# Vision tower in one launch: key and query transposes in turns, a split handed over in parts, FFN steps placed anew

## Chip, cores and metric

One core of one Trainium2 chip. The metric is the device time of one execution in microseconds (us), the median of several runs.

## What is computed

A tokenizer (three patch levels, gathered along Hilbert curves, then one fused projection), an attention layer, and a transformer block with a dense MLP and a mixture of four experts of which each token uses two. 16 images, 256 tokens each, 192 channels, 12 heads of 16. Cut to what the change touches:

```python
h = tokens(x)                                   # (16, 256, 192)
h = h + attn(layernorm(h))                      # phase 0: qkv, softmax, residual, norm
z = layernorm(h)
qkv = ln(z) @ in_w.T + in_b                     # phase 1: attention in the block
x = z + softmax(q k^T / 4) v @ out_w.T + out_b
x = x + gelu(x @ mlp_w1 + b) @ mlp_w2 + b       # dense MLP, hidden 768
xm = ln(x); top-2 gates of xm @ gate_w.T
for e in range(4): x += comb[e] * (gelu(xm @ exp_w1[e] + b) @ exp_w2[e] + b)
```

## The kernel before, in words

`prepare_and_tokenize` splits the weights into high and low parts and writes the tokens to memory. `tower` then works on pairs of images (512 tokens), eight pairs. Its loop (`pipeline`) is software-pipelined: a turn computes both attentions of pair i and, woven between them, the MLP and experts of pair i-1. Ahead of the loop stands one attention with no FFN beside it (here called the opening pass), then seven turns, then the last pair's FFN alone. Every engine has its own program; they meet by semaphores.

**Attention.** A turn has two phases, a = 0 and a = 1, each with two token blocks, b = 0 and b = 1 (one image each). In `prepare` TensorE makes queries, keys and values (L1370 to L1374), then transposes the keys and the queries in three groups each (L1411); ScalarE copies the keys and one half of the queries out of PSUM (L926, L933), VectorE the other half (L1154). `maximum` multiplies queries by keys for six pairs of heads (L1427), and VectorE takes row maxima (L1161). Before the first pair, TensorE waits until all three query groups have been copied. The maxima, negated, are transposed and added by a DMA to the query tile; `score` (L1449) then gives shifted scores, ScalarE their exponentials (L947), `pv` the products with the values (L1466), and `context` transposes the result back (L1477). For block 1 the maxima and the scores of block 0 alternate.

**FFN.** Its work is a list of steps (`ffn_steps`). There are 30 tiles, 6 for the dense MLP and 24 for the experts: a step ("tile", c, d) does the up product of tile c (`up`, L1492 to L1496, five matmuls for each of two halves, the products of high and low parts) and the down product of tile d = c - 2 (`down`, L1510), with a gelu on ScalarE (L963) between. A step ("split", s, b) transposes the input of block b (s = 2 for the MLP, s = 3 for the experts; L1381, L1383); ScalarE writes the high parts (`ffn_hi`: xh at L899, then xch twice, L900 and L901) and VectorE the low parts (`ffn_lo`: xl at L1137, xcl at L1138). The first tile after a split waits for xcl, the last of these. "sum", "stats" and "norm" (VectorE) form the second norm, "gate" the gates, "expert" (L1242) adds a bank of products to the output.

**The order.** The table `BESIDE` says at which point of a turn how many of the FFN steps are done: "start" to "parts" at the start of a phase, "heads0"/"heads1" within `prepare` just before the transposes of block 0/1, "ready" behind those of block 0, "max0" behind each maxima pair of block 0, "next" behind the transposes of block 1, "both" before the second maxima pair of block 1 is followed by scores, "mid" between the exponentials of block 0 and of block 1, "end" behind the phase, "chain1" and "chain2" in phase 1 around the two layer norms that VectorE computes between the phases, "proj" and "over" around the output projection. A point counts for every engine: each does its own part of the step there, in its own order. On ScalarE a filled "mid" costs two table loads, as exponential and gelu need different tables (L879).

**PSUM.** Five banks form a ring. `Ring` gives each product (split, up, qk, k, q, max, score and so on), in TensorE's order, the bank that comes free first by a count; the product waits for the copies out of the bank's last product. So a new order gives new banks too.

## Time and profile before

| | us |
|---|---|
| median of 3 runs (lowest, highest) | 1533.11 (1532.68, 1535.27) |
| the profiled execution, its own time | 1535.31 |
| its span, first to last instruction | 1533.5 |
| TensorE busy with matmuls / weight loads | 1344.9 / 1161.4 |
| VectorE busy | 817.6 |
| ScalarE busy | 789.9 |
| mean granted TensorE clock | 0.959 of full |

A matmul's span on TensorE overlaps the next one's, so that rows in a timeline start closer to each other than they last; the distance of two starts is the cost of one. In square brackets stand the idle time of the engine before a row and the instruction that ended it. The turn looked at is the third of the loop, from 561.06 to 735.34 us.

### The profile page before, as it was taken

To read this page: it belongs to the slowest core of one execution; us is meant where nothing else is said; L and a number is where in the kernel's file an instruction comes from. 1 tells how busy PE (TensorE), PEld (TensorE's weight loads), DVE (VectorE), ACT (ScalarE), POOL (GpSimd) and SP (SyncE) were. 2 spreads that over 40 slices of the span, in tenths; PEclk is the share of its full clock that TensorE was granted. 3 is DMA by queue.
4 is the path that set the end of the run, shared out by engine and by line. 5 is a ranking of instruction groups with operands and counts; after the bars stand their busy time and mean duration, and the time that the engine had idled before them with its cause. 6 is when DMAs were issued, how large, how long until landed. Compare 5 with 4: busy or idle time off the path is not lost.

```text
span 1533.5 us, 28384 instructions
## 1 busy us (share of the span) xinstructions
PE 1344.9 (88%) x9664; PEld 1161.4 (76%) x9664; DVE 817.6 (53%) x2380; ACT 789.9 (52%) x1640; POOL 101.6 (7%) x117
## 2 busy tenths in 40 slices
PE   6965788999899988999899988999899988999889
PEld 3662668796878878796878878796878868796889
DVE  6656636564465636565474646465564645455421
ACT  3634554646464654646454553746455553746332
POOL 7420000000000000000000000000000000000000
PEclk7988898999999999999999999999999999999889
DMA  5630000000000000000000000000000000000000
GB/s 136 142 134 2 1 12 12 2 7 13 7 13 6 2 19 12 2 6 13 8 13 6 2 19 2 12 6 13 8 12 7 2 19 1 13 6 3 16 1 11
DMA packets 25470, 27.69 MB, mean 18 GB/s; under 512 B 3537, under 2 KB 22898, under 8 KB 25173
## 3 DMA queue, kind: packets, MB, share of 16 engines
q1 hardware_dynamic: 23206, 22.64, 5.1%
q0 software_dynamic: 1568, 2.36, 0.7%
q8 instruction: 94, 1.54, 0.4%
q14 instruction: 76, 0.61, 0.1%
q10 hardware_dynamic: 526, 0.54, 0.1%
HBM read 18.44 MB, written 6.68 MB: 16 GB/s over the span
## 4 chain that ended last, share of the span: by engine, by line
PE 61%; DVE 15%; ACT 8%; issue 7%; DMA 1%; DVEq 0%; SPq 0%; ACTq 0%; POOL 0%; PEldq 0%
PE mlp_bank L1510 17%; PE ring L1449 5%; PE ring L1427 5%; PE ring L1492 4%; DVE mx L1161 4%; PE ring L1493 3%; PE ring L1494 3%; PE ring L1495 3%; PE ring L1496 3%; PE ring L1411 3%; PE ctx_bank L1466 3%; ACT keep_prob L947 2%; ACT L879 2%; PE ring L1370 1%; PE ring L1371 1%
## 5 line engine op out<-in xcount | busy, mean ns | idle before, releaser
L963 ACT ACTIVATE gel<-ring,keep_b 128x256 f32<-128x256 f32 x480 | 201.1, 470 | 357.9 <-PE ring L1496 357.6
L1510 PE MATMUL mlp_bank<-keep_w,gel 128*128 128x192 f32 x1920 | 356.0, 330 | 0.0
L1510 PEld LDWEIGHTS mlp_bank<-keep_w,gel 128*128 128x128 f32 x1920 | 319.6, 193 | 0.0
L1161 DVE TENSOR_REDUCE mx<-ring 128x2 f32<-128x512 f32 x384 | 241.4, 683 | 79.0 <-PE ring L1427 77.9
L1492 PE MATMUL ring<-xh,keep_w_h 128*128 128x256 f32 x480 | 161.5, 336 | 22.3 <-DVE xcl L1138 20.8
L1427 PE MATMUL ring<-kT,qT 128*128 128x256 f32 x768 | 134.4, 307 | 32.2 <-DVE mx L1161 25.3
L947 ACT ACTIVATE keep_prob<-ring 128x512 f32<-128x512 f32 x256 | 135.4, 626 | 44.3 <-PE ring L1449 42.7
L1427 PEld LDWEIGHTS ring<-kT,qT 128*128 128x128 f32 x768 | 106.2, 194 | 61.4 <-DVE mx L1161 37.1
L1493 PE MATMUL ring<-xl,keep_w_h 128*128 128x256 f32 x480 | 137.3, 286 | 0.0
L1494 PE MATMUL ring<-xh,keep_w_l 128*128 128x256 f32 x480 | 136.7, 285 | 0.0
L1449 PE MATMUL ring<-qT,kT 128*128 128x512 f32 x384 | 129.6, 437 | 7.9 <-ACT keep_prob L947 5.4
L1495 PE MATMUL ring<-xch,keep_w_c 128*128 128x256 f32 x480 | 136.5, 284 | 0.0
L1496 PE MATMUL ring<-xcl,keep_w_c 128*128 128x256 f32 x480 | 136.4, 284 | 0.0
L1242 DVE SCALAR_TENSOR_TENSOR x<-mlp_bank,comb,x 128x192 f32<-128x192 f32 x128 | 47.3, 411 | 161.8 <-PE mlp_bank L1510 154.0
L1492 PEld LDWEIGHTS ring<-xh,keep_w_h 128*128 128x128 f32 x480 | 92.7, 193 | 32.0 <-DVE xcl L1138 24.7
L1449 PEld LDWEIGHTS ring<-qT,kT 128*128 128x128 f32 x384 | 64.6, 188 | 46.8 <-ACT keep_prob L947 16.5
L1493 PEld LDWEIGHTS ring<-xl,keep_w_h 128*128 128x128 f32 x480 | 93.3, 194 | 0.0
L1494 PEld LDWEIGHTS ring<-xh,keep_w_l 128*128 128x128 f32 x480 | 93.2, 194 | 0.0
L1496 PEld LDWEIGHTS ring<-xcl,keep_w_c 128*128 128x128 f32 x480 | 92.9, 194 | 0.0
L1495 PEld LDWEIGHTS ring<-xch,keep_w_c 128*128 128x128 f32 x480 | 92.9, 194 | 0.0
L1466 PE MATMUL ctx_bank<-keep_prob,v 128*32 128x256 f32 x1024 | 68.5, 385 | 25.8 <-DVE cT L1180 25.8
L1154 DVE CAST qT<-ring 64x512 fp32r<-64x512 f32 x96 | 60.7, 677 | 49.5 <-PE ring L1411 48.1
(242 smaller groups left out, 2160.0 us busy)
## 6 DMA issues: line engine op xcount, KB each, us to landing
h<-h_tokens SPq DMA_DIRECT2D x8, 384.0 KB, 3.3
keep_prob<-h_tokens SPq DMA_DIRECT2D x8, 384.0 KB, 3.7
out<-x SPq DMA_DIRECT2D x16, 192.0 KB, 2.0
keep_w<-in_w SPq DMA_DIRECT2D x1, 2880.0 KB, 9.8
h_tokens<-keep_hout SPq DMA_DIRECT2D x14, 192.0 KB, 2.2
raw<-in_w SPq DMA_DIRECT2D x5, 384.0 KB, 3.6
rawc<-in_w SPq DMA_DIRECT2D x10, 192.0 KB, 5.0
qT<-msT SPq DMA_DIRECT2D x64, 12.0 KB
```

The source lines that it names most:

```text
L947: act.activation(prob(n % NPROB), slot(i, name)[:, :].rearrange("p (g n) -> p g n", g=2), ACT.Exp, scale=float(D) ** -0.5).then_inc(read_s ...
L963: ins = act.activation(gel[:, c % NGEL, q], slot(i, name)[:, q * N:(q + 1) * N], ACT.Gelu, bias=keep["b1"][:, m:m + 1])
L1161: dve.tensor_reduce(mx[:, n // HP, n % 2, n % HP // 2 * 2:n % HP // 2 * 2 + 2], slot(i, name)[:, :].rearrange("p (g n) -> p g n", g=2), AX ...
L1427: mm = pe.matmul(slot(i, name)[:, k * N:(k + 1) * N], qT[b][:, 2 * g + k, p, half * P:(half + 1) * P], kT[b][:, 2 * g + k, :], start=True, ...
L1449: pe.matmul(slot(i, name)[:, :].rearrange("p (h n) -> p h n", h=2), kT[b][:, 2 * g + k, kb * P:(kb + 1) * P], qT[b][:, 2 * g + k, :, :], s ...
L1466: mm = pe.matmul(ctx_bank[32 * j:32 * j + 32, c0:c0 + N], v[:, b, kb, 4 * g + j, :], prob((2 * w + j // 2) % NPROB)[:, j % 2, :], start=(k ...
L1492: pe.matmul(o, wh, xh, start=True, stop=False)
L1493: pe.matmul(o, wh, xl, start=False, stop=False)
L1494: pe.matmul(o, wl, xh, start=False, stop=False)
L1495: pe.matmul(o, wc, xch, start=False, stop=False)
L1496: mm = pe.matmul(o, wc, xcl, start=False, stop=True)
L1510: mm = pe.matmul(o[:, k * E:(k + 1) * E], gel[:, c % NGEL, q, k * P:(k + 1) * P], keep["w2"][:, e, m * E:(m + 1) * E], start=False, stop=( ...
```

## The change

It has four parts. (1) TensorE transposes key and query groups in turns (k0, q0, k1, q1, k2, q2), and ScalarE copies them in that order. (2) Maxima pair m < 3 waits for query group m alone. (3) The first tile after a split waits part by part: for xh before its first matmul, for xl before the third, for xch before the fourth, for xcl before the fifth; the second and third matmul change places, and two new semaphore signals say when xh and xl are written. (4) The table `BESIDE` has new counts.

```diff
@@ ring_products @@
     def prepare(a, b):
         return ([("qk", a, b, 0), ("qk", a, b, 1), ("v", a, b)] + [("negmax", a, 0)] * b + beside(f"heads{b}", a, 0)
-                + [(x, a, b, g) for x in "kq" for g in range(3)])
+                + [(x, a, b, g) for g in range(3) for x in "kq"])
@@ BESIDE (two of its eight lines) @@
-    ("start", 0, 2), ("parts", 0, 2), ("heads0", 0, 5), ("ready", 0, 3), ("max0", 0, 1), ("max0", 0, 0),
+    ("start", 0, 2), ("parts", 0, 3), ("heads0", 0, 6), ("ready", 0, 2), ("max0", 0, 0), ("max0", 0, 2),
...
-    ("both", 0, 2), ("mid", 0, 1), ("end", 0, 6), ("start", 1, 0), ("chain1", 1, 4), ("chain2", 1, 4),
+    ("both", 0, 6), ("mid", 0, 4), ("end", 0, 1), ("start", 1, 0), ("chain1", 1, 4), ("chain2", 1, 4),
@@ scalar: ffn_hi, prepare @@
-                act.copy(xh[:, t], slot(i, name)[:, 0:N])
+                act.copy(xh[:, t], slot(i, name)[:, 0:N]).then_inc(S["fhi_copy"], 1)
...
+                if isinstance(i, int) and a == 0:
+                    act.wait_ge(cleared, 2 * b + 2)
                 for g in range(3):
                     name = ("k", a, b, g)
                     act.wait_ge(*full(i, name))
                     act.copy(kT[b][:, 2 * g:2 * g + 2, :], slot(i, name)[:, :].rearrange("p (g n) -> p g n", g=2))\
                        .then_inc(read_sem(i, name), 1)
-                if isinstance(i, int) and a == 0:
-                    act.wait_ge(cleared, 2 * b + 2)
-                for g in range(3):
                     name = ("q", a, b, g)
@@ vector: ffn_lo @@
-                dve.wait_ge(*at(i, "fhi_copy", n))
-                dve.tensor_tensor(xl[:, t], slot(i, name)[:, 0:N], xh[:, t].bitcast(F32), ALU.subtract)
+                dve.wait_ge(*at(i, "fhi_copy", 2 * n + 1))
+                dve.tensor_tensor(xl[:, t], slot(i, name)[:, 0:N], xh[:, t].bitcast(F32), ALU.subtract)\
+                   .then_inc(S["flo_copy"], 1)
@@ tensor: prepare, maximum, up @@
-                for x_, src in (("k", ks), ("q", qs)):
-                    for g in range(3):
+                for g in range(3):
+                    for x_, src in (("k", ks), ("q", qs)):
...
-                if m == 0:
-                    for k in range(3):
-                        pe.wait_ge(*read(i, ("q", a, b, k)))
+                if m < 3:
+                    pe.wait_ge(*read(i, ("q", a, b, m)))
...
-                if m2 == 0 and e < 2:
-                    pe.wait_ge(*read(i, ("split", 2 + e, b)))
+                n = 2 * e + b
                 wait_room(pe, i, name)
                 for q in range(2):
...
+                    new = m2 == 0 and e < 2 and q == 0
+                    if new:
+                        pe.wait_ge(*at(i, "fhi_copy", 2 * n))
                     pe.matmul(o, wh, xh, start=True, stop=False)
+                    pe.matmul(o, wl, xh, start=False, stop=False)
+                    if new:
+                        pe.wait_ge(*at(i, "flo_copy", n))
                     pe.matmul(o, wh, xl, start=False, stop=False)
-                    pe.matmul(o, wl, xh, start=False, stop=False)
+                    if new:
+                        pe.wait_ge(*at(i, "fhi_copy", 2 * n + 1))
                     pe.matmul(o, wc, xch, start=False, stop=False)
+                    if new:
+                        pe.wait_ge(*read(i, ("split", 2 + e, b)))
                     mm = pe.matmul(o, wc, xcl, start=False, stop=True)
```

What the table does, by tiles (T6/4 is up of tile 6 and down of tile 4):

| point, phase | before | now |
|---|---|---|
| parts 0 | T0, T1 | T0, T1, T2/0 |
| heads0 0 | T2/0 T3/1 T4/2 sum, stats | T3/1 T4/2 sum, stats, T5/3, norm of block 0 |
| ready 0 | T5/3, norm, split (3,0) | split (3,0), T6/4 |
| max0 0 | T6/4 - T7/5 sum, stats - T8/6 - norm | - T7/5 sum - stats - T8/6 - norm |
| next 0, both 0 | gate T9/7, then T10/8 expert 2 | both: gate T9/7 T10/8 expert 2 T11/9 T12/10 |
| mid 0, end 0 | T11/9; T12/10 to T16/14 with expert 3 | T13/11 expert 3 T14/12 T15/13; T16/14 |
| ready 1, max0 1 | T24/22; T25/23 behind pair 2 | T24/22 behind pair 0; T25/23 behind pair 2 |
| heads1 1, next 1 | expert 7 T26/24; T27/25 | expert 7 T26/24 T27/25 |
| mid 1, end 1 | nothing; T28/26 | T28/26 expert 8; T29/27 |
| proj 1, over 1 | expert 8 T29/27; down 28, down 29, expert 9 | down 28; down 29, expert 9 |

TensorE's order in phase 0, block 0, from the transposes to the first maxima (L1411 transposes, L1492 and following tile 5 before and tile 6 now, L1381 and L1383 the split (3,0), `kT,qT` the maxima). Before:

```order
L1411 MATMUL ring<-keep_ident,ks 128x128 x8
...
L1411 MATMUL ring<-keep_ident,qs 128x128 x8
...
L1411 MATMUL ring<-keep_ident,qs 128x128 x4
...
L1492 MATMUL ring<-xh,keep_w_h 128x256
...
L1510 MATMUL mlp_bank<-keep_w,gel 128x192 x4
...
L1381 MATMUL ring<-keep_ident,xm 128x128 x2
L1383 MATMUL ring<-keep_ident,xm 64x128 x2
...
L1427 MATMUL ring<-kT,qT 128x256 x4
```

Now:

```order
L1411 MATMUL ring<-keep_ident,ks 128x128 x4
...
L1411 MATMUL ring<-keep_ident,qs 128x128 x4
...
L1381 MATMUL ring<-keep_ident,xm 128x128 x2
L1383 MATMUL ring<-keep_ident,xm 64x128 x2
...
L1493 MATMUL ring<-xh,keep_w_h 128x256
L1494 MATMUL ring<-xh,keep_w_l 128x256
...
L1497 MATMUL ring<-xl,keep_w_h 128x256
...
L1517 MATMUL mlp_bank<-keep_w,gel 128x192 x4
...
L1426 MATMUL ring<-kT,qT 128x256 x8
```

No tile stands between the transposes and the split any more, and the split's first tile follows it with no maxima between.

ScalarE's order in phase 1, between the exponentials of block 0 and those of block 1 (`cT` is the copy for the context, `primer` an operation that makes the table load happen there). Before:

```order
L947 ACTIVATE keep_prob<-ring 128x512
L939 ISA
L940 CAST msT<-ring 24x256
L951 REGISTER_ALU
L952 COPY cT<-ctx_bank 128x256
...
L946 REGISTER_ALU
L947 ACTIVATE keep_prob<-ring 128x512
```

Now:

```order
L939 CAST msT<-ring 24x256
L879 ACT_TABLE_LOAD
L879 ACTIVATE primer<-primer 128x1
...
L951 COPY cT<-ctx_bank 128x256
...
L962 ACTIVATE gel<-ring,keep_b 128x256 x2
L879 ACT_TABLE_LOAD
L879 ACTIVATE primer<-primer 128x1
...
L946 ACTIVATE keep_prob<-ring 128x512 x2
```

Tile 28's gelu and two table loads have come between.

## Rows read from the trace of the kernel before

**Rows 1.** The page: busy time of each engine, share of the span, instructions.

```profile
PE 1344.9 (88%) x9664; PEld 1161.4 (76%) x9664; DVE 817.6 (53%) x2380; ACT 789.9 (52%) x1640; POOL 101.6 (7%) x117
```

**Rows 2.** Busy time by stretch: one turn, then stretches of it; PEclk is the granted clock.

```profile
core 0: us, PE busy (x) PEld busy (x) DVE busy (x) ACT busy (x) POOL busy (x), PEclk, DMA share, GB/s
561.06:735.34 174.28, 157.96 (x1173) 138.54 (x1173) 95.37 (x285) 93.74 (x197) 5.85 (x7) 0.98 0.03 9
...
584.50:587.90 3.40, 1.31 (x9) 1.12 (x10) 1.54 (x5) 1.00 (x3) 1.00 (x1) 1.00 0.02 5
587.90:591.30 3.40, 3.40 (x15) 3.40 (x15) 0.95 (x2) 0.84 (x2) 0.00 (x0) 0.50 0.02 2
...
601.60:605.00 3.40, 3.40 (x13) 3.39 (x13) 3.36 (x8) 0.53 (x2) 0.71 (x1) 0.50 0.00 0
```

**Rows 3.** Timeline of TensorE in that turn, the waits spoken of.

```profile
564.44 0.38 PE L1492 MATMUL ring<-xh,keep_w_h 128*128 128x256 f32 x1 [1.42 <-DVE xcl L1138]
...
585.18 0.43 PE L1381 MATMUL ring<-keep_ident,xm 128*128 128x128 f32 x2 [2.38 <-DVE xm L1119]
...
587.71 0.43 PE L1492 MATMUL ring<-xh,keep_w_h 128*128 128x256 f32 x1 [1.41 <-DVE xcl L1138]
...
600.94 1.89 PE L1427 MATMUL ring<-kT,qT 128*128 128x256 f32 x8 [2.02 <-DVE mx L1161]
...
688.60 0.74 PE L1427 MATMUL ring<-kT,qT 128*128 128x256 f32 x4 [0.67 <-DVE mx L1161]
...
712.62 0.88 PE L1477 MATMUL ring<-keep_ident,cT 128*128 128x128 f32 x6 [0.49 <-ACT cT L952]
```

**Rows 4.** Timeline of TensorE: two FFN steps that follow each other.

```profile
572.26 0.42 PE L1492 MATMUL ring<-xh,keep_w_h 128*128 128x256 f32 x1
...
573.58 1.46 PE L1510 MATMUL mlp_bank<-keep_w,gel 128*128 128x192 f32 x8
574.74 0.41 PE L1492 MATMUL ring<-xh,keep_w_h 128*128 128x256 f32 x1
```

**Rows 5.** Timeline of ScalarE and VectorE: query copies of phase 0, block 0.

```profile
579.57 1.55 ACT L933 CAST qT<-ring 64x512 fp32r<-64x512 f32 x3
...
581.73 1.88 DVE L1154 CAST qT<-ring 64x512 fp32r<-64x512 f32 x3
```

**Rows 6.** Timeline of VectorE and ScalarE: parts of the splits (2,0) and (3,0).

```profile
563.64 0.42 DVE L1137 TENSOR_TENSOR xl<-ring,xh 128x256 fp32r<-128x256 f32 x1 [2.35 <-ACT xch L901]
...
586.51 0.36 ACT L901 CAST xch<-ring 64x256 fp32r<-64x256 f32 x1
...
587.25 0.41 DVE L1138 TENSOR_TENSOR xcl<-ring,xch 64x256 fp32r<-64x256 f32 x1
```

**Rows 7.** Timeline of VectorE: sum of block 1, and the maxima behind its statistics.

```profile
595.92 0.56 DVE L1252 TENSOR_TENSOR x<-mlp_bank,y 128x384 f32<-128x384 f32 x1 [1.12 <-PE mlp_bank L1510]
...
600.20 2.57 DVE L1161 TENSOR_REDUCE mx<-ring 128x2 f32<-128x512 f32 x4
```

**Rows 8.** Timeline between the phases: expert sums 3 and 5, and phase 1's split.

```profile
647.15 0.74 DVE L1242 SCALAR_TENSOR_TENSOR x<-mlp_bank,comb,x 128x192 f32<-128x192 f32 x2 [4.22 <-PE mlp_bank L1510]
...
662.32 0.74 DVE L1242 SCALAR_TENSOR_TENSOR x<-mlp_bank,comb,x 128x192 f32<-128x192 f32 x2 [6.78 <-PE mlp_bank L1510]
...
670.15 0.66 PE L1351 MATMUL ring<-keep_ident,y 128*128 128x128 f32 x4 [0.36 <-DVE y L1103]
```

**Rows 9.** Timeline: contexts and exponentials at "mid", phase 0, then phase 1.

```profile
631.87 1.28 ACT L879 ACT_TABLE_LOAD   x1
...
632.21 0.82 PE L1477 MATMUL ring<-keep_ident,cT 128*128 128x128 f32 x6
...
633.37 1.09 ACT L947 ACTIVATE keep_prob<-ring 128x512 f32<-128x512 f32 x2
...
714.23 1.09 ACT L947 ACTIVATE keep_prob<-ring 128x512 f32<-128x512 f32 x2 [1.67 <-PE ring L1449]
```

**Rows 10.** Timeline of TensorE in the opening pass: waits before maxima.

```profile
100.79 1.19 PE L1427 MATMUL ring<-kT,qT 128*128 128x256 f32 x8 [1.25 <-ACT qT L933]
...
103.34 0.71 PE L1427 MATMUL ring<-kT,qT 128*128 128x256 f32 x4 [0.48 <-DVE mx L1161]
```

More of the change, by code:

```diff
@@ L587 @@
 BESIDE = [
[L588 to L593 removed]
+    ("start", 0, 2), ("parts", 0, 3), ("heads0", 0, 6), ("ready", 0, 2), ("max0", 0, 0), ("max0", 0, 2),
+    ("max0", 0, 1), ("max0", 0, 1), ("max0", 0, 1), ("max0", 0, 0), ("heads1", 0, 1), ("next", 0, 0),
+    ("both", 0, 6), ("mid", 0, 4), ("end", 0, 1), ("start", 1, 0), ("chain1", 1, 4), ("chain2", 1, 4),
+    ("parts", 1, 2), ("heads0", 1, 0), ("ready", 1, 0), ("max0", 1, 1), ("max0", 1, 0), ("max0", 1, 1),
+    ("max0", 1, 0), ("max0", 1, 0), ("max0", 1, 0), ("heads1", 1, 3), ("next", 1, 0), ("both", 1, 0),
+    ("mid", 1, 2), ("end", 1, 1), ("proj", 1, 1), ("over", 1, REST),
 ]
@@ L705, in tower @@
                    ln_out=4, ln4_out=2, y_sum=NBLK, h_beta=1,
-                   res=2, u_copy=1, hi_copy=4, fhi_copy=4, qk_hi=8, neg_hi=4, neg_done=4, pv_done=24,
+                   res=2, u_copy=1, hi_copy=4, fhi_copy=8, flo_copy=4, qk_hi=8, neg_hi=4, neg_done=4, pv_done=24,
                    pair_read=4, third_read=4, rs_done=8,
```

6 lines of the change are left out of this document (1 added, 5 removed).

## The prediction

> **What bounds the kernel.** I read the busy times first: TensorE works 88% of the span, its weight loads beside it, no other engine over 53% [rows 1]. So the end is moved by TensorE's waits and by its clock. A turn of the loop (seven of them) lasts 174.3 us with 158.0 of matmul [rows 2]: some 16 us of waits. Two stretches of 3.40 us in it run at a granted clock of 0.50, the 1.2 GHz level, each right behind waits [rows 2]. The timeline of TensorE in that turn then says where its waits stand [rows 3]: 1.42 us before FFN tile 0, for the last of the split's four parts; 2.38 before the transposes of expert split (3,0), for the normed rows, and 1.41 more before tile 6, for the parts of that split; 2.02 before maxima of the first group, for VectorE; 0.67 for the same in the second phase; 0.49 at a context. The reader is to see that these are four different causes, and the change touches each.
>
> **Price list.** A whole FFN step (ten up matmuls, four down) takes 574.74 - 572.26 = 2.48 us of TensorE, its ten up matmuls 1.32 of them, 0.13 each [rows 4]. The six copies of keys and queries cost ScalarE 0.52 each (1.55 for three), VectorE's three 1.88 [rows 5]; a maximum costs VectorE 0.64 (2.57 for four [rows 7]). No arithmetic is added or taken away; what changes is which wait ends last.
>
> **1. Split handed over in parts.** Before, tile 0 or 6 starts when the last part is written. ScalarE's last copy begins at 586.51, VectorE's last subtraction at 587.25 and the matmul 0.46 later, at 587.71 [rows 3, 6]. That last subtraction is not earlier now, since VectorE still waits for both copies; but four of the first five matmuls are issued ahead of it. Saved: 4 x 0.13 = 0.5 us where the tile really waits. That is tile 0 (1.42 of wait) and tile 6; tiles 3 and 18 come long after their split, there the added waits are free (bounds: 0.1 us lost each, 0 taken). Tile 0: **0.5 per turn**. VectorE comes late there anyway, 2.35 us idle at the turn of the loop [rows 6]; one sum fewer in its tail could give up to 0.4 more, taken as 0.
>
> **2. First phase, first token block.** Before: three FFN steps, key and query transposes, tile 5, wait 2.38, split, four maxima products, wait 1.41, tile 6. Now: tile 5 stands ahead of the transposes, and VectorE does the norm before its query copies, not after. The norm no longer waits behind the 1.88 us of copies [rows 5], so what TensorE waits for after its transposes is the first query copy, which frees the bank of the split. The split starts at 585.18 - 0.5 (part 1) - 1.88 + 0.63 for that copy = 583.4, TensorE is through at 585.18 - 2.38 - 0.5 = 582.3: a wait of 1.1 [rows 3]. Then tile 6 follows directly on its split, with no maxima between: 0.4 for the first copy, 0.8 for the subtractions. Sum 2.3 against 3.8, 1.5; I take **1.2 per turn**, for the one late next is VectorE, whose maxima start some 0.8 us later than before (bounds 0.5 and 2).
>
> **3. The low clock behind it.** 3.40 us at 0.50 cost half, 1.7 us. Before, the two waits together were 3.8 us, and TensorE was busy 1.31 of the 3.40 us from 584.5 [rows 2]; now 2.3 with the transposes among them. Bounds: 0 (it falls all the same) and 1.7. I take 1.7 in four of the seven turns, **6.8 us in all**.
>
> **4. Maxima before the next heads.** Tile 7 and its sum stand one product pair earlier, the statistics chain where it was. VectorE goes from the sum to the next maximum in 600.20 - 595.92 = 4.28 us [rows 7], TensorE runs out of the five banks during it: the 2.02 becomes some 2.3, before the last pair instead of the last two. The second low stretch (601.6 to 605.0) probably stays, but now VectorE's negated maxima end about then too. I take **-0.2 per turn** (bounds -1 and +1.7).
>
> **5. Second token block.** The gate and tile 9 stood between transposes and maxima and covered the copies; they now come after two maxima pairs, with tiles 10 to 12. The maxima no longer wait for all three query groups, only each for its own; still the second pair needs ScalarE's fifth copy. At 0.52 a copy some 0.4 us of that shows: **-0.4 per turn** (bounds 0 and -1.3, the last a wait as in the opening pass, part 8). In the second phase the same happens twice: tile 24 now comes after the first pair, tile 27 ahead of the transposes. The 0.67 wait [rows 3] goes, of which the negated maxima give back half, and the copies of the last block cost about that: 0.
>
> **6. Four tiles leave the stretch that covers the norms.** There, TensorE had eleven tiles, now seven. What VectorE needed them for is the order: expert sum 5 at 662.32 after 6.78 us of idling, then the double norm, and TensorE waits 0.36 at 670.15 [rows 8]. The three tiles behind that sum stay, so the 0.36 stays. Ahead of it the 6.8 us of idling shrink by 4 x 2.48 = 9.9, less what moves away with the tiles, expert sum 3 of 0.74 with 4.22 of wait before it [rows 8]: 6.8 - 9.9 + 5.0 = 1.9 us of slack remain. Cost 0; if the cover were gone each microsecond would be a microsecond.
>
> **7. A tile between the blocks of the second phase.** There, ScalarE reached its first exponential 714.23 - 712.62 = 1.61 us after the context transposes began, behind a 0.49 wait [rows 3, 9]; in the first phase, with a tile and two table loads between, 633.37 - 632.21 = 1.16 [rows 9]. So tile 28 is nearly free there: 0.49 + 0.45 = 0.9, less what ScalarE is late from before: **0.7 per turn** (bounds 0 and 1.4). The two added loads are 1.28 us each, with the exponential 0.22 behind the load's end [rows 9], and lie beside tile 28. The Trainium skill, ScalarE: Activation LUTs, section What ACT_TABLE_LOAD costs, counts a drain with every switch of table set, 2.66 us in all. By that rule the first exponential would come 1.2 us later, and this term -0.5; no such time stands in the rows between the load and the exponential here, so the trace disagrees.
>
> **8. Outside the loop.** In the opening pass no FFN covers anything: 1.25 us before the first maximum, for the last query copy, then 0.48 a pair for VectorE [rows 10]. With each pair waiting for its own group VectorE starts up to 1.0 earlier, four times, and ScalarE takes half of it back in two: **2.5**. In the last FFN tiles 0 and 6 gain by part 1: **1.0**.
>
> **Sum.** 7 x (0.5 + 1.2 - 0.2 - 0.4 + 0.7) = 12.6; with 6.8, 2.5 and 1.0: 22.9 us less. The profiled execution took 1535.3 with a span of 1533.5; against its own time that gives 1512.4, and against the median of 1533.1, 2.2 below it, **1510**.
>
> **Rivals.** *(a) The clock stays low in every turn, or part 7 gives nothing*: 1533 - 16 = 1517, or 1522 with both. For: the granted clock fell in both places in every turn. Against: less waiting than before. Chance 0.25. By the page's rule on drains the sum would be 7 x 1.2 = 8 us worse, 1518; 0.03, as this trace shows no drain. *(b) No gain*: the waits only change places, since VectorE's maxima and statistics bound the first phase whatever TensorE does: it is busy 3.36 of 3.40 us behind the 2.02 wait, which speaks for it, and 0.95 of 3.40 behind the first waits, against it [rows 2]. 1530 to 1536, chance 0.05. *(c) Slower*: with no tile between transposes and maxima, the last three of a turn's four blocks wait as in the opening pass [rows 10]: 1.25 + 3 x 0.48 = 2.7 us where maxima stand alone, 1.25 in each of the two where scores lie between. That is 5.2 less the 0.67 of today, 4.5 a turn; it decides from 3.2, the sum of the gains elsewhere (0.5 + 1.2 - 0.2 + 0.7 + 1.0 for the clock). In full 1533 + 7 x (4.5 - 3.2) - 3.5 = 1539, and 1563 if the clock falls at two of these places in every turn (7 x 3.4). For: the opening pass has the same order with the same engines. Against: each pair waits for its own group now, and in the loop a tile follows the first or second pair and lets VectorE catch up. Chance 0.10.
>
> **Numbers.** Forecast 0.57, (a) with the rule 0.28, (b) 0.05, (c) 0.10. A measurement of this kernel tells 0.2%, 3 us, from no change. Forecast and (a) are faster: 0.85; (b) splits into 0.05 the same; slower 0.10. Upward the range takes in (a) with a little more, 1526; downward all seven clock stretches gone (5 us) and the upper bounds of parts 1 and 7 (5 us), 1498.
>
> **To see in the profile after.** A turn of 171.5 us instead of 174.3; before tile 0 less than 1 us of wait; the wait before the split (3,0) about 1.1; granted clock near 1.00 behind tile 6 in most turns; 0.4 at the split of the second phase, unchanged; the first exponential of the second phase's second block 1.2 us after its context. If instead waits over 1 us stand before the maxima of three blocks, (c) is right; if before the second phase's split TensorE idles over 1 us, part 6 was wrong.

## The result, and the profile after

The changed kernel takes 1509.83 us (median of 4 runs, 1509.56 to 1518.27), the kernel before beside it 1533.09 (1532.68 to 1535.27). The ratio is 0.9859 with a 95% interval of 0.9823 to 0.9894. The profiled execution took 1509.87 with a span of 1508.1, where before it was 1535.3 and 1533.5. Executions of one kernel differ by up to 13 us, as their clock does (the changed kernel's second took 1518.27 at a mean granted clock of 0.970 where the profiled one had 0.976), so that effects of a part are read from single turns, and medians only say what is left of them.

The page of the changed kernel, busy times and the chain that ended last:

```profile
span 1508.1 us, 28749 instructions
PE 1329.4 (88%) x9664; PEld 1145.3 (76%) x9664; DVE 818.2 (54%) x2380; ACT 825.5 (55%) x1672; POOL 100.9 (7%) x117
...
PE 60%; DVE 17%; issue 8%; ACT 8%; DVEq 0%; DMA 0%; ACTq 0%; POOL 0%; SPq 0%; PEldq 0%
```

TensorE still sets the end, with as many matmuls as before [rows 1]. Where the 25.4 us of span went is read from two starts, that of the loop's first turn and that of the last pair's FFN (1406.67, before 1430.64): the opening pass ends at 206.13 instead of 212.06 (5.9 us), the seven turns take 1200.5 instead of 1218.6 (18.0 us, 2.6 a turn), and what follows 101.4 instead of 102.9 (1.4 us).

Busy time by stretch of the changed kernel: three turns, and the low-clock stretch in two of them (columns as in rows 2).

```profile
core 0: us, PE busy (x) PEld busy (x) DVE busy (x) ACT busy (x) POOL busy (x), PEclk, DMA share, GB/s
720.46:893.01 172.55, 157.25 (x1173) 137.62 (x1173) 95.25 (x284) 98.26 (x201) 5.83 (x7) 0.99 0.03 9
893.01:1064.14 171.13, 155.62 (x1173) 135.96 (x1173) 95.26 (x284) 98.23 (x201) 5.83 (x7) 1.00 0.03 9
1064.14:1235.32 171.18, 155.68 (x1173) 136.02 (x1173) 95.25 (x284) 98.17 (x201) 5.85 (x7) 1.00 0.03 9
...
744.70:748.10 3.40, 3.40 (x14) 3.40 (x15) 0.16 (x1) 0.84 (x2) 0.00 (x0) 0.51 0.02 5
587.70:591.10 3.40, 3.40 (x16) 3.40 (x14) 3.22 (x11) 1.72 (x4) 1.00 (x1) 0.51 0.00 0
```

The reader is to see two things. A turn with nothing but full clock takes 171.1 or 171.2; before, none of the seven turns had that. And a turn with a stretch at half clock behind tile 6 (744.7 here, 1260.2 in the last turn) takes some 1.5 us more. Before, the seven turns had a stretch in this place and one behind the maxima each; of these fourteen two are left here and one (587.7) there.

Timeline of TensorE in the turn from 1064.14, its waits of over 0.3 us up to the second block's maxima, then the split of the second phase and the last contexts:

```profile
1064.14 0.43 PE L1381 MATMUL ring<-keep_ident,y 128*128 128x128 f32 x2 [1.09 <-issue]
1066.72 0.39 PE L1497 MATMUL ring<-xl,keep_w_h 128*128 128x256 f32 x1 [0.38 <-DVE xl L1136]
1085.98 0.44 PE L1381 MATMUL ring<-keep_ident,xm 128*128 128x128 f32 x2 [1.01 <-DVE qT L1154]
1087.10 0.38 PE L1493 MATMUL ring<-xh,keep_w_h 128*128 128x256 f32 x1 [0.46 <-ACT xh L899]
1088.20 0.39 PE L1497 MATMUL ring<-xl,keep_w_h 128*128 128x256 f32 x1 [0.60 <-DVE xl L1136]
...
1095.87 0.39 PE L1493 MATMUL ring<-xh,keep_w_h 128*128 128x256 f32 x1 [0.38 <-DVE mx L1161]
...
1101.52 0.71 PE L1426 MATMUL ring<-kT,qT 128*128 128x256 f32 x4 [2.26 <-DVE mx L1161]
1105.91 0.39 PE L1436 MATMUL ring<-keep_ident,ms 128*24 128x128 f32 x2 [0.79 <-DVE ms L1172]
1110.91 0.74 PE L1426 MATMUL ring<-kT,qT 128*128 128x256 f32 x4 [0.48 <-ACT kT L928]
...
1170.44 0.66 PE L1351 MATMUL ring<-keep_ident,y 128*128 128x128 f32 x4 [0.37 <-DVE y L1102]
...
1200.83 0.74 PE L1426 MATMUL ring<-kT,qT 128*128 128x256 f32 x4 [0.42 <-ACT kT L928]
1202.59 0.71 PE L1426 MATMUL ring<-kT,qT 128*128 128x256 f32 x4 [0.42 <-DVE mx L1161]
...
1224.19 0.87 PE L1476 MATMUL ring<-keep_ident,cT 128*128 128x128 f32 x6 [0.49 <-ACT cT L951]
```

Against [rows 3]: 1.42 before tile 0 became 0.38, now inside the tile, at the matmul that needs the subtraction. 2.38 before split (3,0) became 1.01, and its releaser is no longer the norm but a query copy of VectorE (L1154), which holds the bank. 1.41 before tile 6 became 0.46 and 0.60. 2.02 became 2.26 and now 0.79 more stands before the negated maxima. 0.37 at the second phase's split is what it was [rows 8].

How far the turn is ahead of before can be followed from point to point. At the negated maxima of the first block it stands at 1105.91 - 1064.14 = 41.8 after the turn's start, before at 606.5 - 561.1 = 45.5: 3.7 ahead, some 1.8 of it clock (what two stretches cost in a turn of e1_turns below; an estimate, as the first of them lies elsewhere in that kernel). The first scores start 59.66 after the turn's start where before they started 57.52 after it, but with two more tiles of 2.48 done: 2.8 ahead. At the second phase's split it is 2.8 ahead, at the end of the turn 3.1.

### The profile page after: what moved, and what is told of

Read it like the earlier page. It is cut to its first block, busy times and chain, and to the rows that moved or that the text cites. A ratio compares the mean times of both kernels' runs of the same rounds, so it can differ in the third digit from the quotient of the medians.

```text
span 1508.1 us, 28749 instructions
## 1 busy us (share of the span) xinstructions
PE 1329.4 (88%) x9664; PEld 1145.3 (76%) x9664; DVE 818.2 (54%) x2380; ACT 825.5 (55%) x1672; POOL 100.9 (7%) x117
## 4 chain that ended last, share of the span: by engine, by line
PE 60%; DVE 17%; issue 8%; ACT 8%; DVEq 0%; DMA 0%; ACTq 0%; POOL 0%; SPq 0%; PEldq 0%
PE mlp_bank L1517 17%; DVE mx L1161 5%; PE ring L1448 4%; PE ctx_bank L1465 4%; PE ring L1426 4%; PE ring L1493 4%; PE ring L1497 3%; PE ring L1411 3%; PE ring L1503 3%; PE ring L1500 3%; PE ring L1494 3%; ACT keep_prob L946 2%; ACT L879 2%; PE ring L1370 1%; PE ring L1374 1%
## 5 line engine op out<-in xcount | busy, mean ns | idle before, releaser
L879 ACT ACT_TABLE_LOAD x79 | 101.4, 1283 | 1.4
L1154 DVE CAST qT<-ring 64x512 fp32r<-64x512 f32 x96 | 63.6, 679 | 54.5 <-PE ring L1411 54.5
```

What stands on the lines that cost most here:

```text
L879: act.activation(primer[:, place:place + 1], primer[:, 0:1], function)
```

## The experiments

Each kernel was timed in five rounds beside the kernel before. The first column of the table is the ratio to it; the second the time from the first negated maxima of one turn to those of the next (start of their transposes, L1436 in the changed kernel) where the granted clock was 1.00 throughout, the third that of turns with one stretch of 3.4 us at half clock behind tile 6 (in e1_turns this stretch begins ahead of tile 6, see there). One profiled execution of each kernel gives six such turns, from the loop's first negated maxima to its last.

| kernel | ratio, 95% interval | turn at full clock | with one such stretch |
|---|---|---|---|
| before | 1 | none | none (with two: 174.03 to 174.32) |
| changed | 0.9859 (0.9823 to 0.9894) | 171.00, 171.08, 171.26 | 172.54, 172.78 |
| e1_turns | 0.9954 (0.9938 to 0.9970) | 172.59 | 174.07 to 174.11 (with two: 174.42) |
| e2_split | 0.9923 (0.9900 to 0.9946) | none | none (more stretches: 173.15 to 174.09) |
| e3_table | 1.0028 (1.0012 to 1.0044) | 174.13 to 174.30 | none (with two: 176.42) |
| e4_mid | 0.9902 (0.9878 to 0.9926) | 171.92, 172.13 | 173.37 to 173.82 |
| e5_grouped | 0.9843 (0.9817 to 0.9869) | 170.46 to 170.78 | 172.09 |
| e6_all3 | 1.0130 (1.0107 to 1.0153) | 175.03 | 176.82, 176.98 |
| e7_norm_behind | 0.9961 (0.9946 to 0.9976) | none | 173.93 to 174.23 |
| e8_whole | 0.9930 (0.9911 to 0.9949) | 171.90 | 173.52 to 173.86 |
| e10_cover | 0.9972 (0.9959 to 0.9985) | 172.72 | 174.07 to 174.23 |
| e12_tile9 | 0.9779 (0.9752 to 0.9806) | 169.53 | 170.77, 170.85 |
| e13_tile9_early | 0.9783 (0.9767 to 0.9799) | none | 170.59 to 170.83 |
| e14_both | 0.9714 (0.9697 to 0.9731) | 168.42, 168.47 | 169.98 to 170.27 |

**The three parts of the change, each alone.** First the transposes in turns with each maxima pair waiting for its own query group:

```diff
-                + [(x, a, b, g) for x in "kq" for g in range(3)])
+                + [(x, a, b, g) for g in range(3) for x in "kq"])
...
-                if m == 0:
-                    for k in range(3):
-                        pe.wait_ge(*read(i, ("q", a, b, k)))
+                if m < 3:
+                    pe.wait_ge(*read(i, ("q", a, b, m)))
```

> The kernel before, with keys and queries transposed in turns and each maxima pair waiting only for its own query group; order of FFN steps and hand-over of the split as before. Theory A (the prediction's terms, each alone): the opening pass gains; in the changed kernel it took 5.9 us less where 2.5 were forecast. If all 5.9 are this edit, the opening pass ends at 206.1 instead of 212.1, the loop's turns keep 174.1 (a tile covers the copies there), total 1527. Theory B: part of the 5.9 belongs to the new hand-over of the split of tokens (no tile runs in the opening pass, so it should not) or to chance: then 1530 or more. Theory C: the turns gain as well, since maxima start earlier in all four blocks, 0.5 us a turn: 1523. Low-clock stretches: two in every turn still, by A and B.

It gave 7 us by the ratio, 6 by the medians. From one negated maximum to the next in the opening pass, where nothing but attention runs, it takes 14.15, 48.38 and 14.32 us; the kernel before has 15.31, 49.50 and 15.31, the changed kernel 14.16, 48.86 and 14.33. So the edit saves about 1.1 in each of the three later blocks. The first block gains as much: from its first key transposes to its negated maxima it takes 11.38 for 12.51 (the changed kernel 11.36). That is 4.4 in all. The changed kernel's opening pass is 5.9 shorter. 2.4 of that stands ahead of its first key transposes, which start at 94.33 instead of 96.72, with a mean granted clock of 0.91 up to there instead of 0.84; in this kernel they start at 98.12. What stands ahead of them varies so from execution to execution and isn't the edit's.

The loop's turns kept their 174.1, but not as A said. The timeline of TensorE in one of them, and the stretch at half clock behind that row (columns as in rows 2):

```profile
752.98 0.66 PE L1410 MATMUL ring<-keep_ident,qs 128*128 128x128 f32 x4 [2.75 <-DVE qT L1153]
...
753.60:757.00 3.40, 3.40 (x16) 3.40 (x15) 2.08 (x5) 1.42 (x3) 1.00 (x1) 0.50 0.00 0
```

With the old table, the new order of products gives the last query group the bank of the first one, which VectorE's copy frees late: the 2.38 before split (3,0) is gone and 2.75 stands inside the transposes. The low stretch now begins there, ahead of the split, and the one behind the maxima is gone in five of the six turns measured. With two stretches a turn takes 174.42, 0.3 more than before: in the loop, the edit alone loses a little and the clock gives it back. By A's 1527 the ratio would be 0.9960, so A's total holds; its "all 5.9" doesn't (B's "part by chance" does), nor do its two stretches in every turn. C, that the turns gain too, is out.

Second, the split handed over in parts alone (its main lines):

```diff
-            if m2 == 0 and e < 2:
-                pe.wait_ge(*read(i, ("split", 2 + e, b)))
...
+                    if new:
+                        pe.wait_ge(*at(i, "fhi_copy", 2 * n))
                     pe.matmul(o, wh, xh, start=True, stop=False)
                     pe.matmul(o, wl, xh, start=False, stop=False)
+                    if new:
+                        pe.wait_ge(*at(i, "flo_copy", n))
+                    pe.matmul(o, wh, xl, start=False, stop=False)
```

> The kernel before, with only the FFN split handed over in parts. Theory A: four of a tile's first five matmuls run ahead of the last subtraction at tile 0 and at tile 6, 0.5 us each in every turn, 1.0 in the last FFN: 1533 - 7 - 1 = 1525, and the low clock behind tile 6 stays in most turns (its waits are 2.4 + 0.9, 3.3 in sum). If shorter waits alone free the clock in that place, up to 7 x 1.7 = 12 us more: 1513. Theory B: VectorE's maxima bound the first phase, so what tile 6 gains is lost in the 2.02 wait behind it: only tile 0 counts, 1533 - 3.5 - 1 = 1528.5.

The median is 1523.85, 11.8 below the kernel before of its chip: more than A's 8, less than with the clock free in every turn. Its profiled execution was the slowest of its six (1534.95, the lowest 1521.96), and there the turns took 173.15 to 174.09, where they take 174.03 to 174.32 before. Four of them have a stretch twice as long (6.8 us), which ate the gain; the two with stretches like those before take 173.15 and 173.74. So this edit is worth its 8 us, or next to nothing, or more, by what the clock does beside it. B's 1528.5 would be a ratio of 0.9970, outside the interval.

Third, the new places of the FFN steps alone (the first of the table's six changed lines):

```diff
-    ("start", 0, 2), ("parts", 0, 2), ("heads0", 0, 5), ("ready", 0, 3), ("max0", 0, 1), ("max0", 0, 0),
+    ("start", 0, 2), ("parts", 0, 3), ("heads0", 0, 6), ("ready", 0, 2), ("max0", 0, 0), ("max0", 0, 2),
```

> The kernel before, with only the new places of the FFN steps; transposes three of a kind, first maxima wait for all three query groups, split handed over whole. Theory A: part 2 gives 0.8 a turn (norm ahead of the query copies), part 7 0.7, part 4 -0.2, but each of the turn's three blocks without a tile ahead of its maxima waits about 1.0 for the last query copy: 7 x (0.8 + 0.7 - 0.2 - 2.0) = -5, and the clock stretch behind tile 6 goes in most turns, +7 to +12: 1526 to 1531. Theory B (the table does the work, hand-over and transposes are worth little in the loop): 1533 - 7 x 2.6 + 2 = 1517.

Slower than before, by 0.28%, though five of the six turns measured had the full clock. Timeline of TensorE in this kernel, the maxima of a turn's last three blocks and split (3,0) of the next:

```profile
784.21 0.97 PE L1427 MATMUL ring<-kT,qT 128*128 128x256 f32 x6 [1.46 <-ACT qT L933]
...
855.08 0.61 PE L1427 MATMUL ring<-kT,qT 128*128 128x256 f32 x3 [1.17 <-DVE qT L1154]
...
876.10 1.22 PE L1427 MATMUL ring<-kT,qT 128*128 128x256 f32 x8 [1.27 <-DVE qT L1154]
878.67 0.71 PE L1427 MATMUL ring<-kT,qT 128*128 128x256 f32 x4 [0.79 <-DVE mx L1161]
...
932.74 0.44 PE L1381 MATMUL ring<-keep_ident,xm 128*128 128x128 f32 x2 [0.42 <-DVE xm L1119]
935.35 0.38 PE L1492 MATMUL ring<-xh,keep_w_h 128*128 128x256 f32 x1 [1.95 <-DVE xcl L1138]
```

This is rival (c) of the prediction: with no tile between transposes and maxima, three blocks wait 1.46, 1.17 and 1.27 for the last query copy, as in the opening pass [rows 10], and the last 0.79 more for VectorE. Both theories missed: B's 1517 by far, and A's 1526 to 1531 too, though A had the waits, for the ratio makes it 1537. Alone the three parts change the time by -0.46%, -0.77% and +0.28%, in sum by -0.95%; together by -1.41%. The difference lies between the table and the first part: on top of the table (e8_whole below) transposes and own-group waits are worth 0.98%, alone 0.46%.

**The change without one part.** All but the hand-over:

> The whole change but the hand-over of the split in parts: new table, transposes in turns, own-group waits. Together with the runs so far this makes the pairs complete. Theory A (the hand-over is worth 0.5 us at tile 0 and 0.5 behind the split of expert 1 in a turn, and the clock stretch that falls or not with it): its turns without a low stretch take 172.0, 1.0 above the changed kernel's, and a low stretch behind tile 6 stands in more of them: 1510 + 7 + 5 = 1522 (in the kernel before, the hand-over alone was worth 11.8 by the medians). Theory B (only the clock makes the hand-over's worth in the kernel before; with this table the clock is clean either way): 171.3 a turn, 1512.

The turn at full clock takes 171.90 for 171.0 to 171.1: the hand-over is worth 0.85 a turn of plain waiting, A's 1.0. And in five of the six turns measured the stretch behind tile 6 is back. Timeline of TensorE, tile 0 and the neighbourhood of tile 6:

```profile
1078.13 0.39 PE L1490 MATMUL ring<-xh,keep_w_h 128*128 128x256 f32 x1 [1.08 <-DVE xcl L1137]
1097.50 0.44 PE L1380 MATMUL ring<-keep_ident,xm 128*128 128x128 f32 x2 [1.00 <-DVE qT L1153]
1100.11 0.38 PE L1490 MATMUL ring<-xh,keep_w_h 128*128 128x256 f32 x1 [1.95 <-DVE xcl L1137]
```

The wait before tile 6 is 1.95 in one piece, in the changed kernel 0.46 and 0.60. 0.7% of 1535 is 11 us: 6 of waits, and the rest fits the clock. A's 1522 is what the ratio gives; B is out.

The norm of the first block behind its query copies again:

```diff
-    ("start", 0, 2), ("parts", 0, 3), ("heads0", 0, 6), ("ready", 0, 2), ("max0", 0, 0), ("max0", 0, 2),
+    ("start", 0, 2), ("parts", 0, 3), ("heads0", 0, 5), ("ready", 0, 3), ("max0", 0, 0), ("max0", 0, 2),
```

> The changed kernel, with the norm of the first token block placed behind its query copies again (tile 5 still ahead of the transposes). Theory A: VectorE does 1.88 us of copies first, the wait before the split (3,0) grows from 1.0 to about 2.4, 1.2 a turn lost: 1510 + 8 = 1518, and if the clock falls behind it again in every turn, 7 x 1.7 less the few that fall today: 1528. In the opening pass nothing changes (206.1). Theory B: the norm's place is worth nothing, as VectorE bounds the stretch up to the negated maxima in either order: 1510 to 1512, the wait before the split longer but the 2.26 and 0.79 waits shorter by as much.

```profile
930.55 0.43 PE L1381 MATMUL ring<-keep_ident,xm 128*128 128x128 f32 x2 [2.37 <-DVE xm L1118]
931.66 0.38 PE L1493 MATMUL ring<-xh,keep_w_h 128*128 128x256 f32 x1 [0.46 <-ACT xh L899]
932.76 0.39 PE L1497 MATMUL ring<-xl,keep_w_h 128*128 128x256 f32 x1 [0.60 <-DVE xl L1136]
```

That is its timeline of TensorE at the split: the 2.37 is back, with the norm as its releaser, and everything behind it as in the changed kernel. A turn with one stretch takes 173.9 to 174.2, that of the changed kernel 172.5 to 172.8: 1.3 for the waits, and the stretch is there in every turn. A's 1528 beside 1533.1 is a ratio of 0.9967; 0.9961 was measured. B, that VectorE would take the gain back, is out.

All three query groups waited for, transposes still in turns:

> The changed kernel, with the transposes in turns, but the first maxima pair of a block waiting for all three query groups again. Theory A (the waits are what counts): the distances between negated maxima go to those of the run with the table alone, 27.3, 60.4 and 19.5 instead of 26.7, 59.1 and 18.6, 2.9 us a turn, and the opening pass to 15.3 for 14.2; 1510 + 20 + 4 = 1534. Theory B (order and waits halve it): 1.4 us a turn, 1522. Alternating costs ScalarE 0.09 a copy, so by A the distances can even be 0.5 above those of the table alone: 1540.

1.3% slower than before, the worst of all. At full clock a turn takes 175.03 where the table alone takes 174.2, and 4.0 above the changed kernel. From one negated maximum to the next the blocks take 27.7, 60.7 and 19.9 us; the table alone 27.3, 60.4 and 19.5; the changed kernel 26.7, 59.1 and 18.6. So with this table the own-group wait carries everything, 1.0 to 1.7 a block, and the alternation without it costs 0.3 to 0.4. A's distances hold, its 1540 was still too low (the ratio gives 1553): only one of the six turns measured had the full clock, and two took 179.65 and 180.30. The opposite cut, three of a kind but own-group waits:

```diff
-                for g in range(3):
-                    for x_, src in (("k", ks), ("q", qs)):
+                for x_, src in (("k", ks), ("q", qs)):
+                    for g in range(3):
```

> The changed kernel, with keys and queries transposed three of a kind again (keys, then queries), each maxima pair still waiting only for its own query group. Theory A (order matters): the first query group is ScalarE's fourth copy, not its second, so the first maximum comes 2 x 0.52 = 1.0 later, less 0.3 since the copies run 0.52 instead of 0.61 apart: 0.7 in each of three blocks of a turn, 171.05 becomes 173, and 3 us in the opening pass: 1527 at the clock of the changed kernel. Theory B (the waits are what counts, the order nothing): the distances between negated maxima stay 26.7, 59.1, 18.6 and 14.2 in the opening pass, and the time is the changed kernel's, 1510.

Here A fell. The ratio is that of the changed kernel, and the turn at full clock is 0.5 shorter; only the opening pass is longer (14.48, 50.01, 14.09 for 14.16, 48.86, 14.33). Two rows say why. First this kernel's timeline of ScalarE and TensorE:

```profile
744.37 1.56 ACT L928 CAST kT<-ring 128x512 fp32r<-128x512 f32 x3 [0.99 <-PE ring L1412]
745.95 1.55 ACT L933 CAST qT<-ring 64x512 fp32r<-64x512 f32 x3
...
746.95 0.44 PE L1382 MATMUL ring<-keep_ident,xm 128*128 128x128 f32 x2 [0.41 <-DVE xm L1119]
```

and then that of ScalarE in the changed kernel:

```profile
1082.80 0.59 ACT L928 CAST kT<-ring 128x512 fp32r<-128x512 f32 x1 [0.99 <-PE ring L1411]
1083.41 0.58 ACT L932 CAST qT<-ring 64x512 fp32r<-64x512 f32 x1
1084.02 0.59 ACT L928 CAST kT<-ring 128x512 fp32r<-128x512 f32 x1
```

With three of a kind the wait before split (3,0) is 0.41 and ends with the norm; in turns it is 1.01 and ends with VectorE's query copy. There are five banks, and by the program's rule the split takes the one of the second of the six transposed groups: a key group when grouped (freed by ScalarE alone), a query group in turns (freed by VectorE as well, whose copy stands behind the norm). And ScalarE's six copies take 3.63 in turns, 3.13 when grouped. What the order gives the first maxima, it takes back there: A's 173 for the turn is out, and B holds for the total, though two of its distances moved (to 26.4 and 59.5, from 26.7 and 59.1).

**Second phase and cover.** The tail of the second phase as before:

```diff
-    ("mid", 1, 2), ("end", 1, 1), ("proj", 1, 1), ("over", 1, REST),
+    ("mid", 1, 0), ("end", 1, 1), ("proj", 1, 2), ("over", 1, REST),
```

> The changed kernel, with the tail of the second phase placed as before: no FFN step between its two blocks, tile 28 behind them, expert sum 4 and tile 29 after the context. Theory A (part 7 of the prediction): the tile hides a 0.5 us wait and part of ScalarE's first exponential, and the turn loses 0.7: 7 x 0.7 = 5 us more than the changed kernel, 2.3 us less than nothing to be seen elsewhere; ratio to the kernel before 0.988 where the changed kernel has 0.985. Theory B (the added table loads and ScalarE's order eat it): no difference, ratio 0.985. In the profile: the time from the negated maxima of the last block to those of the next turn is 67.3 by A and 66.6 by B, and there is no table load between the second phase's blocks.

The turn at full clock is 0.85 to 1.1 longer: A, a little above its 0.7. The time from the last block's negated maxima to the next turn's is 67.5 to 67.7 at full clock for 66.6, where A had 67.3. By the ratios the kernel lies 0.43% above the changed one, more than the 5 us of A, though the two intervals overlap. That the first exponential isn't late is in the timeline of ScalarE in the changed kernel, whose context transposes start at 1215.03:

```profile
1214.01 0.84 ACT L962 ACTIVATE gel<-ring,keep_b 128x256 f32<-128x256 f32 x2 [0.97 <-PE ring L1503]
1214.86 1.28 ACT L879 ACT_TABLE_LOAD   x1
1216.16 0.20 ACT L879 ACTIVATE primer<-primer 128x1 f32<-128x1 f32 x1
1216.27 2.08 ACT L946 ACTIVATE keep_prob<-ring 128x512 f32<-128x512 f32 x4
```

1.24 after the context, and 1.41 behind the start of the table load. By the Trainium skill (ScalarE: Activation LUTs, What ACT_TABLE_LOAD costs) the switch would be 2.66 with its drain; this trace has 1.30 from the load's start to the primer's, and 0.01 from the gelu's end to the load, and disagrees.

One more tile taken from the norms' cover:

```diff
-    ("both", 0, 6), ("mid", 0, 4), ("end", 0, 1), ("start", 1, 0), ("chain1", 1, 4), ("chain2", 1, 4),
+    ("both", 0, 6), ("mid", 0, 5), ("end", 0, 0), ("start", 1, 0), ("chain1", 1, 4), ("chain2", 1, 4),
```

> The changed kernel with one more tile (16) taken out of the stretch that covers the norms at the end of the first phase: six tiles are left there, and five stand ahead of its last context. Theory A (part 6 of the prediction): VectorE has 1.9 us of slack ahead of expert sum 5, a tile is 2.48, so TensorE's wait at the split of the second phase grows from 0.37 by 0.6, and the tile is worth nothing where it goes, as scores and context wait there by 0.7 in all: 0 to +0.6 a turn, 1510 to 1514. Theory B (no slack left): the whole tile shows, 2.5 a turn, 1527. Theory C (the tile covers the 0.7 and 1.0 waits of the last context better than the norms): 1506.

```profile
754.03 0.66 PE L1411 MATMUL ring<-keep_ident,qs 128*128 128x128 f32 x4 [1.44 <-DVE qT L1154]
...
840.06 0.66 PE L1351 MATMUL ring<-keep_ident,y 128*128 128x128 f32 x4 [1.12 <-DVE y L1102]
```

The wait at the second phase's split went from 0.37 to 1.12, by 0.75 where A had 0.6: the slack was about 1.7. But A put the time at 1510 to 1514, and 1530.6 was measured (before: 1535.2). The turn at full clock is 1.65 longer: 1.1 between the negated maxima around that place, the other 0.5 up to the next turn's first block, where the last query transposes now wait 1.44 for a bank that VectorE's query copy frees (1.01 stood there, at the split): moving a step also turned the order in which products take the five banks. That is 12 us of the 17 that the ratios differ by; the rest fits the clock, with a stretch in five of the six turns measured. A had the wait right and left out the banks and the clock. B's 1527 is near the measured total by luck, for its mechanism, a wait longer by the whole tile of 2.48, isn't there. C is out.

**A faster version.** In the changed kernel's turn 2.26 + 0.79 us of waits stand in the first block, for VectorE. Tile 9 needs only the first split of expert 1, so norm, split and gate of the second block can come behind it:

```diff
-        if t == ITILE + 2:
+        if t == ITILE + 3:
...
-    ("max0", 0, 1), ("max0", 0, 1), ("max0", 0, 1), ("max0", 0, 0), ("heads1", 0, 1), ("next", 0, 0),
-    ("both", 0, 6), ("mid", 0, 4), ("end", 0, 1), ("start", 1, 0), ("chain1", 1, 4), ("chain2", 1, 4),
+    ("max0", 0, 2), ("max0", 0, 0), ("max0", 0, 2), ("max0", 0, 0), ("heads1", 0, 1), ("next", 0, 0),
+    ("both", 0, 5), ("mid", 0, 4), ("end", 0, 1), ("start", 1, 0), ("chain1", 1, 4), ("chain2", 1, 4),
```

> The changed kernel with one more FFN tile in the first block's maxima: tile 9 (which needs only the first split of expert 1) runs ahead of the second norm, split and gate, tile 8 two maxima pairs earlier; both phases' scores lose one tile. Theory A: TensorE's waits of 2.26 and 0.79 us in that block are cover not used, since VectorE does maxima and statistics there whatever TensorE does; a tile of 2.48 us in them costs next to nothing, and is taken from a place where TensorE is the bound: 2.0 us a turn, 169.0, total 1510 - 14 = 1496. Theory B: the tile delays the maxima products that VectorE would need, so the negated maxima come later by what the tile takes: no gain, 1510. Theory C: the gate's work on VectorE, later now, makes the scores' stretch wait: 1513 or more.

1.5 a turn at full clock (one turn) where A had 2.0; the ratio 0.9779 lies below the changed kernel's whole interval. B and C are out. One wait of 2.29 is left before tile 9. Then that tile directly behind tile 8:

```diff
-    ("max0", 0, 2), ("max0", 0, 0), ("max0", 0, 2), ("max0", 0, 0), ("heads1", 0, 1), ("next", 0, 0),
+    ("max0", 0, 3), ("max0", 0, 0), ("max0", 0, 1), ("max0", 0, 0), ("heads1", 0, 1), ("next", 0, 0),
```

> The kernel with tile 9 in the first block's maxima (1502.0 beside a kernel before of 1536.3), with that tile directly behind tile 8, ahead of the fourth maxima pair rather than the fifth. There TensorE waited 2.29 us before tile 9, for a bank that a maximum freed, while VectorE was 2.6 us in its statistics. Theory A: tile 9 now runs beside the statistics, and VectorE's next products come 0.3 later at most: 1.7 to 2.0 us a turn, 169.5 becomes 167.7, ratio to the kernel before 0.970. Theory B: VectorE bounds the block whatever order TensorE has, the wait comes back before the negated maxima: 0.978, as now.

Its timeline of VectorE in that block, and at the end the wait of TensorE:

```profile
1099.30 2.48 DVE L1161 TENSOR_REDUCE mx<-ring 128x2 f32<-128x512 f32 x4 [0.36 <-PE ring L1426]
1101.70 0.74 DVE L1113 SCALAR_TENSOR_TENSOR xm<-x,mv,keep_ln_g 128x192 f32<-128x192 f32 x2
1102.48 0.75 DVE L1118 SCALAR_TENSOR_TENSOR xm<-xm,yn,keep_ln_b 128x192 f32<-128x192 f32 x2
1103.15 1.28 DVE L1161 TENSOR_REDUCE mx<-ring 128x2 f32<-128x512 f32 x2
1104.46 0.18 DVE L1169 TENSOR_SCALAR ms<-mx 128x24 fp32r<-128x24 f32 x1
...
1105.06 0.39 PE L1436 MATMUL ring<-keep_ident,ms 128*24 128x128 f32 x2 [1.31 <-DVE ms L1172]
```

B: no difference. The 2.29 is gone, 1.31 stands before the negated maxima instead, and the rows of VectorE show it busy with maxima and norm without a gap from 1099.30 on. In this block VectorE is the bound now; cover for TensorE there is worth nothing more. The turn with a stretch is as long as that of the kernel it is made from (170.6 to 170.8 for 170.8), and the stretch is now in every turn. Last, the same with grouped transposes in the loop and turns in the opening pass:

```diff
+def turns(grouped):
+    return [(x, g) for x in "kq" for g in range(3)] if grouped else [(x, g) for g in range(3) for x in "kq"]
...
-                + [(x, a, b, g) for g in range(3) for x in "kq"])
+                + [(x, a, b, g) for x, g in turns(points)])
```

> As the kernel with tile 9 directly behind tile 8, and keys and queries transposed three of a kind in the loop, in turns in the opening pass. Theory A (what the run with grouped transposes showed: clean turns of 170.5 for 171.05, an opening pass 1.2 longer between its negated maxima): 0.5 a turn less than the kernel it is made from, and the opening pass as in the changed kernel, 3.5 us in all, 0.2%. Theory B (the 0.5 came from VectorE having more time in the first block, which tile 9 takes): no difference.

0.9714: 1493.44 beside 1535.16. Turns with a stretch are 0.5 to 0.6 shorter than those of the kernel it is made from, as A said, and the opening pass has the 14.16, 48.36 and 14.33 of the transposes in turns. Seven such turns are 3.5 of the 8.0 us between the two medians (1501.43 and 1493.44); the rest fits the clock: two of the six turns measured have no stretch and take 168.4, where the kernel it is made from had one in all six.

## Why the prediction was right, and where it was not

The total of 1510 came out at 1509.8, but not by its own terms: the turns gave 18.0 where 19.4 were forecast, the opening pass 5.9 for 2.5, the last FFN 1.4 for 1.0 (in the profiled pair; the medians differ by 23.3, where 22.9 were forecast). The signs that it named are there: 171.5 as the mean of the seven turns, 0.3 to 0.7 before tile 0's third matmul, 1.01 before the split, 0.37 in the second phase, 1.24 for the first exponential. Rivals (a) and (b) are out by the turns, (c) by the maxima: with own-group waits they wait 0.48 in one block, 0.42 twice in another and under 0.3 in the one between.

- **Part 1, hand-over.** Mechanism and size held: 0.85 a turn at full clock without it, for 0.5 at tile 0 and what part 2 counts of it at tile 6. At tile 0 the wait fell by more, from 1.42 to 0.38, but part of it only moved: at the turn's start the wait is 1.09, in the turn from 561.06 it was 0.65.
- **Part 2, first block.** Right: 1.01 for 1.1 before the split, 0.46 and 0.60 for 0.4 and 0.8 behind it; e7_norm_behind gives 1.3 a turn for the norm's place. At the negated maxima the turn is 3.7 ahead, some 1.9 without the clock, where parts 1, 2 and 4 had 1.5.
- **Part 3, clock.** A stretch behind tile 6 costs 1.2 to 2.0 by the table, near the forecast 1.7, and is gone in five of seven turns, not four. The stretch behind the maxima was to stay and is gone in six of seven. In the changed kernel it costs 0.3 to 0.6 (171.59 with it, 171.00 to 171.26 without), in e12_tile9 1.6 (171.07 to 171.17 in three turns, 169.53 without). That the number came out near is partly luck, for the reason given, less waiting ahead of it, doesn't hold by itself: e13_tile9_early has the same waits up to tile 6 (1.01, 0.46, 0.59) and the stretch in six of six turns, e3_table has 0.42 and 1.95 there and the stretch in one of six.
- **Part 4.** 2.26 for 2.3; and the 0.79 before the negated maxima, which was not in the sum, is the same bound showing twice.
- **Part 5, second block.** The step that failed. In the first phase the lead falls by 0.9 between negated maxima and first scores, for -0.4. In the second phase it was put at 0; e4_mid shows 0.95 for part 7, and yet the second phase gains only 0.3, so some 0.65 go there. It gains 0.57 up to its first negated maxima (21.33 after the split for 21.90), loses 0.66 from these to the second block's (18.62 for 17.96), where waits of 0.42 and 0.42 stand at 1200.83 and 1202.59 for the one of 0.67, and gains 0.40 behind them, less than part 7 alone. Part of it is that six copies in turns take ScalarE 3.63, where the 0.52 of the sum makes 3.1; the rest isn't explained.
- **Part 6.** Right at its place (0.37 for 0.36, unchanged; slack 1.9, about 1.7 by e10_cover).
- **Part 7.** 0.95 for 0.7; first exponential 1.24 after the context for 1.2.
- **Part 8.** "ScalarE takes half of it back in two" was wrong: with own-group waits all four blocks gain 1.1, 4.4 by e1_turns for the 2.5 of the sum. In the changed kernel's profile it is 3.9 (its third block is only 0.6 shorter), 2.4 stood ahead of the first transposes, which no edit made, and 0.4 is lost behind the last block.

A turn's terms add up to some 1.3 at full clock (3.1 less the 1.8 that two stretches cost in e1_turns, 174.42 against 172.59) where 1.8 were forecast, 9 us in seven turns for 12.6. The clock gave 7 x 1.8 less the 2 x 1.6 and 0.5 that are left, some 9 us for 6.8. By the changed kernel's own turns two stretches cost 2.1, and the split is 7 and 11; no turn of the kernel before ran at full clock, so it stays an estimate. Two errors of opposite sign and 2.4 us in the preparations made the total look better than its steps. The lower end of the range, 1498, counts 5 us for the upper bounds of parts 1 and 7, which are 7 x (0.4 + 0.7) = 7.7.

Rival (c) was rightly placed and about rightly priced: its 5.2 of waits in three blocks are 4.7 in e3_table (1.46, 1.17, 1.27 and 0.79), and its 4.5 a turn is 4.0 in e6_all3 against the changed kernel. Only the own-group wait keeps it out.

**Open.** Why the clock falls in one turn and not in the next. In the turn from 720.46 TensorE waits 1.01, 0.46 and 0.59 at the split and tile 6, in that from 1064.14 1.01, 0.46 and 0.60; the first has the stretch, the second not. Nor does the length of these waits tell how often: with the same waits at split and tile 6 the stretch is there in two of six turns of the changed kernel, two of six of e12_tile9, three of six of e4_mid and six of six of e13_tile9_early. So how much of the 9 us of clock a like change would give elsewhere isn't known. Nor was the change tried without its table but with both other parts.

## What to carry to other kernels

Judge an edit in an engine-bound loop by turns of equal clock, not by the median alone: here one waiting microsecond removed was worth one (single turns), or next to none (e2_split's profiled execution), or nearly two (e8_whole against the changed kernel, 11 us for 6), by the clock behind it. Two edits that look separate (where the cover stands, what a wait asks for) can be worth more together (transposes and own-group waits 0.98% on top of the table, 0.46% alone); when cover is moved away, first split the wait that it covered. And when a product is moved in a ring of banks, read who frees the bank that it now gets.

## What the hardware showed beside that

- ScalarE's copies of keys (128 partitions) and queries (64) take 0.58 to 0.59 and start 0.61 apart when they alternate; of a kind, three take 1.56 and the next kind starts 1.58 after the first of them (744.37, 745.95). Six take 3.63 or 3.13.
- In the loop the granted clock falls in stretches of 3.4 or 6.8 us, also where TensorE's longest single wait before was 1.01 us (744.70 in the changed kernel).
- Turns with a stretch come out alike to 0.3 us within most kernels (174.07 to 174.11 in four turns of e1_turns, 170.59 to 170.83 in all six of e13_tile9_early), and a part's gain can vanish in them: turns of e2_split's profile take up to 174.09, like those before, with less waiting and longer stretches.
